# One block of engine programs for the attention and the experts, with a count between the two parts

## What was changed

`front` makes its block in a context that outlives it (`lasting`), takes all its semaphores from there, and returns the block and a new semaphore `over`. `experts` adds its programs to the same block, so there is no meeting of all engines between the two. SP, POOL and DVE each add one to `over` as their last step in `front`; SP, PE and ACT wait for a count of three before their first step in `experts`. POOL and DVE go on without that wait. What each engine waits for at the end of `front` stays as it was.

```diff
-def front(nc, keep, dram, w, halved):
+def front(nc, keep, dram, w, halved, lasting):
...
-        pool = Pool(nc, ctx, "att")
+        pool = Pool(nc, ctx, "att", lasting)
...
-        block = ctx.enter_context(nc.Block())
+        over = pool.sem("over")
+        block = lasting.enter_context(nc.Block())
...
             sp.wait_ge(rt["fill_stored"], 16 * E)
+            sp.sem_inc(over, 1)
...
             for u in range(2):
                 pl.wait_ge(scattered[u], 16 * 2 * NB * B)
+            pl.sem_inc(over, 1)
...
             dve.wait_ge(rt["wl_ready"], E * KC)
+            dve.sem_inc(over, 1)
+
+    return block, over
...
-def experts(nc, keep, dram, w, halved):
+def experts(nc, keep, dram, w, halved, lasting, block, over):
...
-        block = ctx.enter_context(nc.Block())
...
+            sp.wait_ge(over, 3)
             for u in range(2):
                 load(u, u)
...
+            pe.wait_ge(over, 3)
             fetch_owner("owner_now", 0)
...
+            act.wait_ge(over, 3)
             copy_x(0)
```

More of the change, by code:

```diff
@@ L161, with __init__ @@
 class Pool:
-    def __init__(self, nc, ctx, tag):
-        self.nc, self.ctx, self.tag = nc, ctx, tag
+    def __init__(self, nc, ctx, tag, sems_ctx=None):
+        self.nc, self.ctx, self.tag, self.sems_ctx = nc, ctx, tag, sems_ctx or ctx
     def sb(self, name, shape, dt):
@@ L173, in sem @@
     def sem(self, name):
-        return self.ctx.enter_context(self.nc.semaphore(f"{self.tag}_{name}"))
+        return self.sems_ctx.enter_context(self.nc.semaphore(f"{self.tag}_{name}"))
     def sems(self, name, n=2):
@@ L1550, in _ @@
             dve.wait_ge(rt["wl_ready"], E * KC)
-def experts(nc, keep, dram, w, halved):
+            dve.sem_inc(over, 1)
+    return block, over
+def experts(nc, keep, dram, w, halved, lasting, block, over):
     with ExitStack() as ctx:
-        pool = Pool(nc, ctx, "exp")
+        pool = Pool(nc, ctx, "exp", lasting)
         some = lambda n, name, shape, dt: [pool.sb(f"{name}{u}", shape, dt) for u in range(n)]
@@ L1813, in program @@
         dram["xs"] = scratch("x_by_expert", (DUMMY + P, ROW))
+        lasting = ctx.enter_context(ExitStack())
         with ExitStack() as halves:
@@ L1832, in program @@
             modulation(nc, first, dram)
-            front(nc, first, dram, w, halved)
+            block, over = front(nc, first, dram, w, halved, lasting)
         routing.close()
-        experts(nc, keep, dram, w, halved)
+        experts(nc, keep, dram, w, halved, lasting, block, over)
 def kernel(**inputs):
```

## What the kernel has to compute

```python
mod = (silu(c) @ wmod).reshape(4, 6, 1, 256)
sa, ca, ga, sb, cb, gb = ...                      # six rows; ga and gb are kept away from zero
h = layernorm(x) * (1 + ca) + sa
x = x + ga * attention(h, wq, wk, wv, wo)         # causal, 16 heads of 16
h = layernorm(x) * (1 + cb) + sb
xn = rms_norm(h, norm_scale)
weights, ids = softmax(top_2(xn @ w_router.T))
u, gate = split(xn @ w_up[ids].T)                 # 8 experts, 512 hidden
x = x + gb * (h + sum(weights * ((u * silu(gate)) @ w_down[ids].T)))
```

## The kernel as it stood

| What | us |
|---|---|
| Median of 3 runs | 1128.64 |
| Lowest and highest run | 1126.01, 1129.27 |
| The profiled execution's own time | 1127.69 |
| Its span in the trace | 1125.7 |
| First load of the experts' part issued (in the span) | 751.93 |
| Last DVE work of `front` ends (741.25 + 4.87) | 746.12 |
| TensorE busy in the span | 986.2 (88%) |

### Its profile

The page is one execution under the profiler, slowest core; times in us unless marked ns, Lnnn a source line. Parts: engine busy times, 40 slices in busy tenths (PEclk is TensorE's granted clock), DMA queues, the critical chain, the costliest instruction groups (busy, mean ns, idle before and its releaser), DMA issues. The chain is left out here.

```text
span 1125.7 us, 20490 instructions
## 1 busy us (share of the span) xinstructions
PE 986.2 (88%) x5994; PEld 569.8 (51%) x5995; DVE 780.4 (69%) x2460; ACT 570.7 (51%) x938; POOL 436.4 (39%) x568
## 2 busy tenths in 40 slices
PE   4898999998999999999999877318999999999995
PEld 2454433333333333333332323317888888888884
DVE  3657688886898889988889854665555555555552
ACT  1454466664766667666576794434333333333331
POOL 1332232222225334253342445433555555555553
PEclk9999999998999999999999988558999999999998
DMA  4396295444257453664534407432444444444443
GB/s 152 123 231 159 95 156 89 68 65 110 38 112 142 61 131 73 112 142 64 136 65 151 178 27 250 198 111 52 80 80 79 83 80 82 80 81 80 81 78 51
DMA packets 85692, 118.96 MB, mean 106 GB/s; under 512 B 16017, under 2 KB 60566, under 8 KB 83958
## 3 DMA queue, kind: packets, MB, share of 16 engines
q1 hardware_dynamic: 68918, 91.03, 35.0%
q0 software_dynamic: 16704, 27.08, 13.6%
HBM read 77.02 MB, written 39.53 MB: 104 GB/s over the span
## 5 line engine op out<-in xcount | busy, mean ns | idle before, releaser
L808 ACT ACTIVATE att_prob<-att_ps 128x384 f32<-128x384 f32 (+2 forms) x384 | 303.0, 812 | 169.5 <-PE att_ps L729 166.9
L609 PE MATMUL att_ps<-att_ks,att_qs 96*128 96x512 bf16 (+3 forms) x768 | 247.3, 334 | 31.8 <-DVE att_negmax L1126 17.9
L1124 DVE CUSTOM_DVE_ANT_0 att_masked<-att_ps,mask 128x128 bf16<-128x128 f32 (+3 forms) x512 | 236.2, 482 | 17.2 <-PE att_ps L609 16.3
L729 PE MATMUL att_ps<-att_qs,att_ks 98*128 98x512 bf16 (+3 forms) x768 | 238.9, 333 | 10.0 <-ACT att_prob L808 8.2
L1002 POOL TENSOR_SCALAR_AFFINE_SELECT att_prob<-att_prob 128x256 f32<-128x256 f32 x256 | 109.2, 427 | 333.7 <-ACT att_prob L808 332.3
L609 PEld LDWEIGHTS att_ps<-att_ks,att_qs 96*128 96x128 bf16 x768 | 75.1, 98 | 248.2 <-issue 65.7
L1126 DVE TENSOR_REDUCE att_negmax<-att_ps 128x1 f32<-128x512 f32 x256 | 175.5, 686 | 28.6 <-PE att_ps L609 24.2
L706 PE MATMUL att_ps<-att_prob,att_vs 128*32 128x512 f32 (+3 forms) x1536 | 168.5, 512 | 1.4 <-POOL att_prob L1002 1.1
L1736 POOL DMA_INDIRECT exp_gb<-batch_gates,exp_batch x71 | 70.0, 986 | 164.2 <-DVE exp_y L1753 90.7
L1727 POOL DMA_INDIRECT out<-exp_y,exp_token x71 | 112.6, 1586 | 28.9 <-issue 21.4
L1770 DVE TENSOR_TENSOR exp_h<-exp_h,exp_ps 128x512 f32<-128x512 f32 x71 | 48.9, 688 | 104.9 <-PE exp_ps L1649 104.9
(11 more groups left out here) (193 smaller groups left out, 1505.0 us busy)
## 6 DMA issues: line engine op xcount, KB each, us to landing
att_qs<-q_parts SPq DMA_DIRECT2D x96, 128.0 KB, 4.6
att_ks<-k_parts SPq DMA_DIRECT2D x96, 128.0 KB, 7.2
exp_x<-x_by_expert SPq DMA_DIRECT2D x71, 129.0 KB, 2.1
wu<-in_wu SPq DMA_DIRECT2D x8, 1024.0 KB, 7.5
q_parts<-prj_parts SPq DMA_DIRECT2D x16, 384.0 KB, 2.5
k_parts<-prj_parts SPq DMA_DIRECT2D x16, 384.0 KB, 2.6
prj_x<-in_x SPq DMA_DIRECT2D x8, 512.0 KB, 5.3
rte_x<-in_x SPq DMA_DIRECT2D x8, 512.0 KB, 5.0
```

The lines of the kernel that those rows point to most:

```text
L609: return nc.tensor.matmul(ps[:, bank, 0:n], qs[g][0:PRODUCTS * DH, head, qt * P:(qt + 1) * P], ks[g][0:PRODUCTS * DH, head, k0:k0 + n], st ...
L729: ins = nc.tensor.matmul(ps[:, bank, at:at + width], ks[g][0:ROWS, head, kt * P:(kt + 1) * P], qs[g][0:ROWS, head, q0:q0 + width], start=T ...
L808: nc.scalar.activation(prob[s % 2][:, head, 0:n], ps[:, ST + 2 * (c % 2):ST + 2 * (c % 2) + 2, :].rearrange("p a n -> p (a n)")[:, 0:n], A ...
L1124: return nc.vector.tensor_tensor_reduce(masked[v][:, 0:n], ps[:, bank, 0:n], keep["mask"][:, BLK - n:], -1.0, -MASKED, ALU.add, ALU.min, out)
```

## Expected

The prediction took the meeting of all engines between the two blocks to bound the kernel where the change acts. Removing it gave 1128.6 - 4.5 = 1124.1 us, with 1122.0 to 1128.6 in 8 of 10 cases.

## Timing with the edit

New time over old: 0.9964, so close to no change.

| What | before | with the change |
|---|---|---|
| Median, 16 runs each | 1129.69 us | 1125.55 us |
| Lowest and highest | 1126.01, 1132.12 us | 1121.87, 1127.64 us |
| Span of the profiled execution | 1125.7 us | 1120.1 us |
| Zero rows known to have landed, SP's last wait of `front` | 746.1 us | 745.4 us |
| First load of the experts' part issued | 751.93 us | 746.67 us |

The kernel became faster: the ratio of the times is 0.9964, with a 95% interval from 0.9954 to 0.9973. Of the median that is 4.1 us.

What follows compares the result with a forecast made beforehand.

Steps and rivals of the forecast that it cites:

- the last condition of SP: End of `front`: the landing of the zero rows held SP 1.3 us; SP then waited 4.5 us more in the meeting.
- the drain of POOL: Meeting between the blocks: POOL came last, its drain running from 745.6 to 750.9 us; SP was let go at 751.1.
- SP's reading of the row registers: Ahead of the experts' first load: 0.75 us, from 751.18 to 751.93, stays behind the count.
- the load: First load of the experts' part: its 2.09 us stay; it is issued at 747.4 instead of 751.93 us.
- nothing else that PE and ACT need came later: Start of the experts' part: PE and ACT start behind the first load, so the whole part and its end move ahead 4.5 us.
- SP add to the count at 746.5: End of `front`: SP adds at about 746.5 us, so the count is three at about 746.6 instead of 751.1.
- The prediction's way to a slower kernel: Experts' loop: fetch stops of half a microsecond in 16 rounds add 8 us, ending near 1132; slower by over 0.3%: 0.08.
- POOL's count could be held as the drain had been: End of `front`: POOL's step of the count might be held like its drain, leaving about 1128.5 us.
- TensorE's clock to be low: Start of the experts' part: PE idles over 20 us in either kernel, so the same low clock was expected.
- 4.5 us of gain: First load of the experts' part issued 4.5 us earlier, taken off the kernel's 1128.6 us; faster by over 0.3%: 0.63.

## Review

### Why the prediction was right

**What bound the place.** The prediction said that the experts' first load could not be issued before the engines had met, and that the last condition of SP (SyncE), which issues it, had been fulfilled long before. It held. In the kernel before, SP saw the zero rows landed at 746.1 us and issued the load at 751.93, 5.8 us later. Between the two stood only SP's way through the meeting and its register reading for the load's address. With the change the same stretch took 1.3 us.

**Which engine held the meeting.** The profile's list of waits put SP's 4.5 us in the meeting down to PE's sequencer, though PE's own drain there was over at 725.5 + 0.5 = 726.0. The prediction took the drain of POOL (GpSimd), 5293 ns, instead, since its end at 750.9 was the last arrival. This was right: that POOL's drain no longer stands between the two parts is the main cause of the measured gain, and two runs show it from both sides. With the two blocks and their meeting kept, and only POOL's drain left out, SP waited 0.2 us in the meeting instead of 4.5, the first load came 1.6 us after SP's wait for the zero rows, and the kernel took 1126.1 us, 0.9969 of the time before (0.9957 to 0.9980). That is most of the gain; the change's own ratio, 0.9964, lies inside this interval. With one block and no meeting, but a drain of POOL ahead of its step of the count, the drain took 5.30 us, and the kernel was back at 1129.14 us, 0.9996 of the time before (0.9983 to 1.0009).

**What stays.** The prediction kept 0.75 us for SP's reading of the row registers and about 2.1 us for the load, and said that nothing else that PE and ACT need came later. From the start of the first register reading, 745.91, to the load's issue, 746.67, it was 0.76 us, and the load took 2.07 us. Two smaller steps did not go as told. The prediction had SP add to the count at 746.5, 0.4 us behind its last wait, where SP's branch had stood, and begin its reading as soon as the count was three. With the change SP's step came 0.1 us behind that wait (745.4 and 745.5), the count was three at 745.5, and 0.4 us more passed before SP's first reading, while PE began its own first reading at 745.6. The two differences cancel, so the sum fitted partly by luck. What SP did in the 0.4 us no run shows; it is no fixed price of the count, as with a drain on POOL ahead of its step SP began to read 0.02 us behind the drain's end (753.26 and 753.28).

**Whether the gain reaches the end.** It does: from the first load to the end of the span were 373.8 us before and 373.4 after. The prediction's way to a slower kernel, a loop of the experts that has to be fetched with stops because the streams are laid out anew, would have added 8 us there; these two numbers show no such addition.

**The count itself.** The prediction left open that POOL's count could be held as the drain had been. It was not: POOL's step was done at 745.0, ahead of DVE's and SP's, which began at 745.5. The Trainium skill, page "Perfetto Trace Analysis", section "Sequencer-only Instruction (DRAIN, etc)", says that the window shown for such an instruction starts when its semaphores are satisfied and holds its execution alone. The trace agrees where the drain stood behind POOL's waits (they ended at 747.91, the drain ran from 747.96 for 5.30 us). POOL's step of the count in the changed kernel does not agree, and there the measurement decides: its window of 10.6 us starts at 734.4, although it waits for the landing of scatters of which the last began on POOL at 741.2. With the drain put ahead of POOL's waits, so that it has no semaphore to wait for, its window of 13.6 us starts at 735.0, and only the last 5.3 lie behind POOL's last scatter. So such a window on POOL can hold a wait, or earlier work of the engine.

**The clock.** The prediction expected TensorE's clock to be low at the start of the experts' part in both kernels, and it was: in the profiles the granted clock over PE's first matmuls of the experts' part was 0.50 (754.0 to 759.9 us before, 748.7 to 754.0 after), which is 1.2 GHz, after more than 20 us without a matmul.

**The size.** The forecast was 4.5 us of gain. The gap from SP's wait for the zero rows to the first load shrank by 5.83 - 1.27 = 4.6 us in the traces, and the median of the runs by 4.1. The ratio's interval is 3.1 to 5.2 us of the time before, so 4.5 lies in it, and the difference of 0.4 us asks for no cause of its own. The time itself was forecast as 1124.1 us and came to 1125.55. Of the 1.45 us between them 0.4 is the smaller gain; 1.05 is the kernel before, whose median was 1128.64 us over the 3 runs that the sum began with and 1129.69 over 16.

### What to carry to other kernels

Before joining two blocks, read the rows of the meeting engine by engine: the one that arrives last sets the price, and the list of waits can name another as the releaser. Where POOL has issued indirect DMAs, its drain can be that one, and a count by semaphores behind the waits for the data replaces it; leaving the drain out of the meeting bought most of the gain here with one argument added (0.9969 against 0.9964). In both cases POOL still waited for its scatters to land. If the drain is to stay, put it right behind POOL's last DMA, so that it runs while the data land: here that cut SP's wait for it from 4.9 to 2.1 us. After such a change, look again at which engines the next part waits for: here SP and VectorE are now done at the same time, and a further gain would need both to be done earlier.

### What the runs showed of the hardware

- A drain of POOL behind indirect DMAs took 5.29 us at the border of the kernel before and 5.30 us when written by hand, whether it began behind the landing of the scatters or, measured from the end of the last scatter on POOL, ahead of it. At the end of the kernel, behind the last indirect add to the output, it took 4.06 to 4.07 us in all five profiles. At the first meeting of the kernel before, where POOL had not yet issued a DMA, it took 46 ns. What it does in that time, and why it has two lengths, no run here shows.
- The Trainium skill, page "VectorE: DVE Perf Modes", section "The DRAIN you can't avoid", describes a second kind of drain, which the runtime places, as a constant of about 12 ns on all engines. The drains of the meetings here come with the ends of the program's own blocks and are nothing like constant: in the meeting between the two blocks of the kernel before, SP's took 7 ns, DVE's 24 ns, PE's 498 ns, ACT's 2214 ns and POOL's 5293 ns.
- The time at which `front` was done varied by more than the change is worth: SP's wait for the zero rows ended between 745.4 and 751.5 us in the five profiles, though none of these kernels differs in the work ahead of that wait. Differences between two profiled spans are therefore read from the stretch in question, not from their ends.
